# The slices of a weight matrix, the filler matmuls and the order of the last pieces of a bag-of-words MLP

**Profile.** How to read it: one execution, slowest core, us unless ns; L and a number is a source line. 1 busy time by engine, 2 the same in 40 slices (tenths; PEclk the granted TensorE clock), 3 DMA queues, 4 the chain that set the end, 5 groups by cost and what they waited for, 6 DMA issues and landing times.

```text
span 45.8 us, 966 instructions; the slowest of 8 cores (45.1 to 45.8 us)
## 1 busy us (share of the span) xinstructions
PE 38.7 (85%) x396; PEld 32.0 (70%) x396; DVE 28.3 (62%) x66; ACT 21.9 (48%) x29; POOL 0.7 (2%) x6
## 2 busy tenths in 40 slices
PE   0699999892899999989999999999999999995000
PEld 0578788790875999957888888888886876683000
DVE  0039999999949996995999968394003008156000
ACT  3703100079999999899983581930003533200000
POOL 3200000000000000000000000000000000000000
PEclk9999999999999999999999999999999999999999
DMA  0299989941005998999999999994000000215700
GB/s 0 57 283 197 218 190 258 294 168 43 0 0 72 286 215 243 240 175 265 333 258 301 310 329 305 256 173 92 2 0 0 0 0 0 89 45 199 226 0 0
DMA packets 2978, 7.00 MB, mean 153 GB/s; under 512 B 442, under 2 KB 1182, under 8 KB 2974
## 3 DMA queue, kind: packets, MB, share of 16 engines
q1 hardware_dynamic: 2974, 6.95, 57.0%
HBM read 6.31 MB, written 0.64 MB: 152 GB/s over the span
## 4 chain that ended last, share of the span: by engine, by line
PE 63%; DMA 17%; ACT 7%; issue 2%; SPq 2%; DVE 1%; DVEq 0%
PE h_ps L385 35%; DMA w_raw<-w_lanes 17%; PE counts L358 11%; PE counts L401 8%; ACT hits L192 5%; PE h_ps L372 3%; ACT w_parts L186 2%; PE counts L394 2%; PE h_ps L401 1%; PE h_ps L340 1%; PE h_ps L379 1%; SPq L156 1%; SPq L161 1%; DVE y_sb L307 1%; DVEq L306 0%
## 5 line engine op out<-in xcount | busy, mean ns | idle before, releaser
L385 PE MATMUL h_ps<-w_parts,hits 128*128 128x512 f32 x70 | 16.6, 393 | 0.2 <-ACT hits L192 0.2
L385 PEld LDWEIGHTS h_ps<-w_parts,hits 128*128 128x128 f32 x70 | 13.0, 189 | 3.0 <-ACT hits L192 0.4
L186 ACT ACTIVATE w_parts<-w_raw 128x1024 fp32r<-128x1024 f32 (+1 forms) x11 | 10.4, 984 | 9.3 <-DMA w_raw<-w_lanes 9.3
L292 DVE TENSOR_TENSOR w_parts<-w_raw,w_parts 128x1024 fp32r<-128x1024 f32 (+1 forms) x11 | 11.9, 1124 | 2.0 <-ACT w_parts L186 1.9
L192 ACT ACTIVATE hits<-counts 128x960 fp32r<-128x960 f32 (+1 forms) x11 | 8.8, 891 | 0.2 <-PE counts L358 0.2
L358 PE MATMUL counts<-codes 100*128 100x40 fp8e4 x256 | 7.7, 179 | 1.4 <-ACT hits L192 0.9
L358 PEld LDWEIGHTS counts<-codes 100*128 100x128 fp8e4 x256 | 7.0, 95 | 2.4 <-DVE codes L277 1.6
L277 DVE TENSOR_SCALAR codes<-planes 100x288 int32<-100x288 int32 (+6 forms) x32 | 8.2, 331 | 0.7 <-PE counts L358 0.7
L340 PE MATMUL h_ps<-ident 128*128 128x256 f32 x22 | 7.1, 487 | 1.5 <-POOL ident L179 1.5
L340 PEld LDWEIGHTS h_ps<-ident 128*128 128x128 f32 x22 | 5.3, 252 | 2.5 <-POOL ident L179 1.5
L300 DVE TENSOR_TENSOR h_sb<-h_ps,h_sb 128x128 f32<-128x128 f32 x4 | 1.0, 287 | 5.8 <-ACT h_sb L197 5.8
(11 more groups left out here) (23 smaller groups left out, 10.5 us busy)
## 6 DMA issues: line engine op xcount, KB each, us to landing
w_raw<-w_lanes SPq DMA_DIRECT2D x9, 512.0 KB, 8.8
w_sb<-w_t SPq DMA_DIRECT2D x1, 625.0 KB, 10.1
w_raw<-w_lanes SPq DMA_DIRECT2D x2, 256.0 KB, 5.8
b_sb<-b SPq DMA_DIRECT2D x1, 312.5 KB, 10.4
y<-y_sb SPq DMA_DIRECT2D x2, 82.5 KB, 3.0
y<-y_sb SPq DMA_DIRECT2D x1, 162.5 KB, 2.2
y<-y_sb SPq DMA_DIRECT2D x1, 150.0 KB, 2.2
y<-y_sb SPq DMA_DIRECT2D x1, 147.5 KB, 2.6
```

Source lines behind the costliest of these rows:

```text
L186: nc.scalar.activation(high_of(c), landed_of(c), ACT.Copy).then_inc(high_made, 1)
L292: nc.vector.tensor_tensor(low_of(c), landed_of(c), high_of(c).bitcast(fp32), ALU.subtract).then_inc(low_made, 1)
L385: last = nc.tensor.matmul(h_ps[:, t, :], hits[:, t, k, :], w1_parts[:, k, :, :].rearrange("p a d -> p (a d)"), start=(k == 0), stop=(k == ...
```

**Timings so far.**

| | before |
|---|---|
| time, median | 47.27 us |
| the profiled execution: its own time, its span | 47.59 us, 45.8 us (slowest core) |
| PE busy | 38.7 us (85%) |
| ACT, DVE busy | 21.9 us, 28.3 us |
| granted TensorE clock, by core | 0.987 to 1.000 |
| h_ps<-w_parts,hits, 512 columns | x70, 16.6 us |
| filler matmuls of 256 columns (L340) | x22, 7.1 us |
| add of b2, last piece (165 columns), first piece (300) | 0.33 us, 0.47 us |
| ScalarE's wait for chunks of W | 8.5 us in 6 waits |

**Reference program.**

```python
B, M, N, D, C = ..., 100, 5000, 256, 625
bipr = zeros((b, N + 1)); bipr[arange(b)[:, None], x] = 1.0   # x: (2048, 100) indices
h = bipr[:, :-1] @ W1.T + b1      # (2048, 5000) @ (5000, 256)
y = h @ W2.T + b2                 # (2048, 256) @ (256, 625)
```

**Change tried.**

`CUT` was 0, 2, 6, 10, ..., 38, 40 and becomes 0, 2, 4, 8, ..., 36, 40: still 11 chunks, the second of 2 slices, the last of 4. The three chunks that tile 0 does in two halves hold 8 slices, not 10. One filler matmul of 256 columns is taken away ahead of the first group; the one of 128 columns after the third becomes 256. Tile 0's transposes come two matmuls later, the first piece of its y two matmuls ahead of the end of tile 1's first layer, its second piece ahead of tile 1's transposes. Tile 1's y is cut into 165, 165 and 295 columns (was 295, 165, 165).

```diff
-    CUT = [0, *range(CHUNK // 2, KT, CHUNK), KT]
+    CUT = [0, CHUNK // 2, *range(CHUNK, KT + 1, CHUNK)]
...
-    CUTS = [[0, 300, C], [0, 295, 460, C]]
+    CUTS = [[0, 300, C], [0, 165, 330, C]]
...
-            def first_layer(t, c):
+            def first_layer(t, c, part=slice(None)):
                 pe.wait_ge(low_made, c + 1)
-                for k in range(CUT[c], CUT[c + 1]):
+                for k in range(CUT[c], CUT[c + 1])[part]:
...
-                if c == NCH - 1:
+                if k == KT - 1:
                     last.then_inc(first_done, 1)
...
-            keep_warm(10, 1)
+            keep_warm(9, 1)
             for n in range(3):
                 count(n)
-            keep_warm(0, 1)
+            keep_warm(1)
...
             first_layer(1, LAST)
+            first_layer(1, LAST + 1, slice(0, CHUNK // 2))
             transposes(0)
-            for c in range(LAST + 1, NCH):
-                first_layer(1, c)
+            first_layer(1, LAST + 1, slice(CHUNK // 2, CHUNK))
+            first_layer(1, LAST + 2, slice(0, CHUNK // 2))
             second_layer(0)
+            first_layer(1, LAST + 2, slice(CHUNK // 2, CHUNK))
+            second_layer(1)
             transposes(1)
-            for n in range(1, len(PIECES)):
+            for n in range(2, len(PIECES)):
                 second_layer(n)
```

**Predicted.** TensorE was taken to bound the kernel nearly from end to end. Tail 0.9 us longer minus 0.15 us left of the head gave 0.7 us slower, 47.95 us, range 47.40 to 48.40.

**Outcome.** Run time went up by 0.78%.

| | before | after |
|---|---|---|
| time, median of 20 runs | 47.24 us | 47.66 us |
| ratio, 95% interval | | 1.0078, 1.0052 to 1.0104: 0.37 us slower |
| the profiled execution: its own time, its span | 47.59 us, 45.8 us | 47.67 us, 45.8 us |
| PE busy | 38.7 us | 39.2 us |
| add of b2, last piece | 0.33 us (165 columns) | 0.47 us (295 columns) |

Medians take all executions and ratios only those that no slower state of the cores disturbed, so a ratio can differ from the quotient of its medians. The profiled execution of the kernel before took 0.35 us more than that kernel's median (47.59 against 47.24 us), while that of the kernel after was at its median (47.67 against 47.66). So the equal spans of their slowest cores don't say that the change cost nothing: the profiles say where time moved, and the runs say how much.

The account below looks back on a forecast made before the run.

Parts of the forecast that it names:

- the wait for the bias: Tail, after tile 1's transposes: some 1.07 us to the bias, 0.32 us hidden by work, so TensorE stands 0.75 us.
- the head gives 0.6 us: Head: an earlier first group and two high matmuls fewer; ScalarE's signs ahead of tile 1 follow by some 0.6 us.
- tile 0's two more full matmuls: All-TensorE stretch: two more full matmuls at 0.227 us each give 0.45 us back, leaving 0.15 us of the head.
- the high matmuls: Head: two high matmuls fewer, at 0.128 us each, give 0.26 us more.
- a half filler at 0.11 us: Head: a half filler costs 0.11 us, so a whole one (two records) was put at 0.44 us.
- The filler taken away: Ahead of the first group: without it the group starts 0.44 us earlier; codes ready at 8.33 us, fillers hold until 9.34.
- the larger last piece: Last piece of y, 295 columns, not 165: its add takes 0.13 us more, its store a little more.
- Its way to a faster kernel: Head's 0.6 us survive whole through removed hidden stalls, bias wait nearer 0.4 us: 47.05 us; chance of faster 0.12.

**Why the prediction was right in direction and too large in size.**

The main cause of the slowdown is the new order of TensorE's tail. The second piece of tile 0's y stood between tile 1's transposes and its bias, and filled TensorE while ScalarE worked. The change runs it earlier, and TensorE then stands 0.75 us for the bias (0.73 to 0.75 on all eight cores), with nothing left to do but what needs it. In the traces the order adds 0.8 us between the first full matmul and the last one (22.9 against 22.1 us with the order alone put back). In the runs the clearest pair has tile 1's y cut as before and ran on one chip: with the new order four runs took 47.63 to 48.20 us, with the old order twelve took 46.88 to 47.41 us, 0.69 us apart by their ratios (1.0104 and 0.9958). With y cut as in the change the size is less certain: with the order alone put back the kernel took 47.23 us and the changed one 47.66, but the ratios (1.0033 and 1.0078) put only 0.21 us between them, and their intervals overlap.

- The prediction said that the wait for the bias would come, at that place, for 0.75 us, since the transposes and the bias take 1.07 us and only 0.32 of that is work. The place and the cause are right. The size is right too, though each of its two parts was 0.07 to 0.08 us too small: it was 1.14 us from the start of the transposes to the next matmul, of which 0.40 was work.
- It said that the head gives 0.6 us and tile 0's two more full matmuls take 0.45 back, so that 0.15 is left. Slices and fillers alone are 0.2 us faster (ratio 0.9958, 0.9918 to 0.9997). On the slowest cores the first full matmul moved from 19.78 to 19.17 us: the first group of counts starts 0.51 us earlier and the high matmuls take 0.12 us less (1.16 instead of 1.28), where 0.44 and 0.26 had been worked out. Its words put a half filler at 0.11 us; that is one of its two records, and the half filler takes 0.22.
- That sum holds for the latest core of an execution and not for the others. Four profiles with the old head have their latest core's first full matmul at 19.65 to 20.16 us (mean 19.88), four with the new one at 19.20 to 19.25 (mean 19.23): 0.65 earlier. The mean over the cores moved from 19.40 to 18.95, 0.45 earlier, and from there to the last matmul the new slices add 0.44 (22.10 against 21.66), so that an average core gains nothing. The runs agree: with slices and fillers alone changed, the mean span of a core was 44.98 us against 44.92 in 29 runs of the kernel before, and the slowest core's 45.31 against 45.57. What the new head gives is that the cores lie closer together.
- The reason given for the 0.6 us is therefore only a part. The filler taken away was to start the first group 0.44 us earlier; between the two kernels' profiles the mean over the cores moved by 0.17 (8.66 to 8.49), since on some cores the codes were the limit, one of them with a wait of 0.92 us for them. What the prediction, which rested on one core, left out is what holds single cores back. In the profile of the kernel before it is the size of the second chunk: four slices land late on some cores (at 9.43 us on one) and stand ahead of the signs in ScalarE's order. On that core TensorE's fourth group waited 0.89 us for a buffer, and the full matmuls began at 20.16 instead of 18.90. In two other profiles with the old head the latest core had run for some 3 us at half the clock, after 11 us (the last part has the rows). That the forecast for the head came out so near is partly luck.
- It said that the larger last piece adds 0.13 us to the last add (0.47 against 0.33: right) and a little to the store. The time shows neither: with the cuts alone changed the kernel was 0.2 us slower (ratio 1.0051, 0.9995 to 1.0107), and in the new order the changed cuts were 0.1 us faster than the old ones (1.0078 against 1.0104), neither clear of the noise.
- Its way to a faster kernel, 47.05 us, left that longer add out; with it, 47.27 - 0.6 + 0.4 + 0.13 is 47.2 us.

The forecast was 0.7 us and the measured difference 0.37 us, and no run says which term holds the missing 0.3. The two profiles suggest the store: the last add ended 0.69 us later in the mean over the cores (42.45 against 41.76), but the wait for the last store was 2.3 us instead of 3.0, and the spans came out alike. Over the eight kernels' profiles this wait was 2.3 to 2.6 us in the four whose tail comes late, among them two kernels of before with nothing but fillers added, and 2.7 to 3.0 in the four others, whatever the cut.

But a profile is one execution, and that of the kernel before was a long one. The mean span of its cores was 45.5 us, where 36 other executions of that kernel had 44.5 to 45.2 (mean 44.9); that of the kernel after was an ordinary one (45.5, where 20 had 45.2 to 45.7, mean 45.4). So in the mean a core's span grew by 0.5 us and not by nothing. And where the runs can be laid beside the profiles on one chip, the shorter wait gave little or nothing back: the new order with the old cuts ends its last add 0.72 us later than the old order with the same head (42.22 against 41.50), and the mean span over their runs grew by 0.73 us (44.98 to 45.71), though the profiles have the wait 0.45 us shorter (2.56 against 3.01). Fillers of 1.10 us between the pieces made the kernel before 1.0 us slower (ratio 1.0218, 1.0133 to 1.0303), although their profile shows the same short wait. Only the changed kernel against the one with the order alone put back looks otherwise (last add 0.82 us later, mean span 0.25 us longer), and their runs were not taken side by side. So that the store gives back the missing 0.3 us is not shown.

What shortens the wait in the profiles is open too. In the kernel before the last packets of core 1 moved by 43.25 us and the last store was taken as landed near 45.4, so 2.2 us passed without a packet; in the kernel after, on core 5, they moved by 44.25 and the end came at 45.4 as well:

```profile
43.00:43.25 0.25, 0.00 (x0) 0.00 (x0) 0.00 (x0) 0.00 (x0) 0.00 (x0) 1.00 0.16 45
43.25:43.50 0.25, 0.00 (x0) 0.00 (x0) 0.00 (x0) 0.00 (x0) 0.00 (x0) 1.00 0.00 0
```

```profile
44.00:44.25 0.25, 0.00 (x0) 0.00 (x0) 0.00 (x0) 0.00 (x0) 0.00 (x0) 1.00 0.04 10
44.25:44.50 0.25, 0.00 (x0) 0.00 (x0) 0.00 (x0) 0.00 (x0) 0.00 (x0) 1.00 0.00 0
```

(First before, then after; the last two columns are the share of the DMA engines that is busy and GB/s.) Over all eight cores of the two profiles the last packet is 2.1 and 1.3 us ahead of the landing in the mean. The Trainium skill, "DMA: Bandwidth & Descriptors", section "Anatomy of one DMA — SWDGE (gpsimd) path", puts the fixed cost of a DMA issued on GpSimd's path at about 2.0 us, most of it the receipt that the last byte has landed in the target memory. These stores are issued by SyncE. The profile of the kernel before comes near that figure with its 2.1 us; that of the kernel after, with 1.3 us, shows less, so in these traces the time behind the last packet isn't a constant.

**What to carry to other kernels.**

A piece of independent work on the engine that bounds the kernel is worth most where it covers the round trip of another engine: count, for each wait of the tail, which matmuls stand between its request and its answer, and move none of them without putting others there. Look at a head on all cores and not on the slowest alone, since a load that lands late on one core can hold a whole queue behind it. And compare the time of a profiled execution with the median of its kernel before two profiles are laid side by side: here one of them was 0.35 us above it, and the 0.7 us between their waits for the last store didn't come back as 0.7 us in the runs.

**What the runs showed that was not expected.**

In the eight profiles the wait for the last store was 2.7 to 3.0 us in the mean over the cores where the last add ended at 41.5 to 41.8 us (means again), and 2.3 to 2.6 us where it ended at 42.2 to 42.5, for 165 as for 295 columns. Single cores overlap: 2.0 to 3.2 us with the order put back, 2.2 to 2.5 us in the changed kernel.

The granted clock fell in the head on core 0 of the kernel with the cuts alone (old slices, old fillers). Lines of its windows: length and TensorE's busy time are the first two numbers behind the stretch, the granted clock stands third from the end:

```profile
10.00:11.00 1.00, 0.71 (x18) 0.53 (x15) 1.00 (x6) 1.00 (x3) 0.00 (x0) 1.00 0.07 20
11.00:12.00 1.00, 1.00 (x36) 1.00 (x36) 1.00 (x5) 1.00 (x2) 0.00 (x0) 0.60 0.00 0
12.00:13.00 1.00, 1.00 (x28) 1.00 (x25) 1.00 (x7) 1.00 (x2) 0.00 (x0) 0.50 0.00 0
13.00:14.00 1.00, 1.00 (x11) 0.63 (x10) 1.00 (x5) 1.00 (x3) 0.00 (x0) 0.50 0.53 70
```

TensorE had stood part of the time from 10 to 11 us, 0.28 us of it for codes, and then ran at 0.5 of the full clock, the lower level of 1.2 GHz, until it rose again after 14 us; two filler records of 256 columns took 1.20 us there and 0.68 elsewhere. The Trainium skill, "TensorE: Matmul & The Clock Gate", section "What's actually happening", tells of a gate that sets the array's clock by how busy it has lately been; this trace agrees, with 0.50 after the stand. Yet on core 5 of the same execution TensorE waited the same 0.28 us at the same time, and on core 6 of the kernel before it waited 0.89 us there, and both kept the full clock.

This fall is seen only with the old head. In the eight profiles three cores fall to it after 11 us, all in kernels with the old slices and fillers; each had stood 0.62 to 0.69 us ahead of the first group and 0.28 us ahead of the fourth (one core that stood 0.68 and 0.28 kept the full clock). With the new slices and fillers no core stands over 0.15 us ahead of the fourth group. Over all executions whose clocks are known, at least one core had a mean granted clock below 0.97 (down to 0.919) in 25 of 55 with the old head and in none of 46 with the new one, where the lowest is 0.973. In the 29 runs of the kernel before on one chip, the 17 without such a core have a median of 47.10 us and the 12 with one 47.57 us; with slices and fillers alone changed it is 47.10 us too. So this may be what the new head gains. Whether the slices or the fillers do it, no run tells apart.
